# Second attention's last key tile in two column halves, with the order of the last layer changed to match

## The diff under test

The last key tile is taken out of the loop over blocks and worked through twice, for the left 512 query columns and then for the right ones (`score_half`, `weigh_half`, `exp_half`, `attend_half`). The left half's sums are copied out, turned, divided, turned back and projected between operations of the right half (`sums_out`, `turn_sums`, `divide_heads`, `turn_heads`, `turned_out`, `project`). The layer norm computes the first half's coefficients before the second half's projection is added (`prompt`). The fill products `keep_clock(WARM[3])` are left out. In the last layer two more `softmax_adj` tiles stand ahead of the f1/f2 products (four, where two stood), the copy of caT goes behind two scaled rho tiles of ScalarE, features 5 to 7 and the base additions get other places in VectorE's order, and `scaled_sums` and `elu_exp` other places in ScalarE's.

```diff
     use(3, "pv", 1)
 
-    BLOCKS = [(j, g) for j in range(T) for g in range(2)]
+    LAST = T - 1
+    BLOCKS = [(j, g) for j in range(LAST) for g in range(2)]
     HG = H // 2
     for j, g in BLOCKS:
         for h in range(HG * g, HG * g + HG):
             use(h % 2, "score", j, h)
     for k in range(NH):
-        use(k, "oN", k)
-    for k in range(NH):
-        use(2 + k, "oT", k)
-    for k in range(NH):
-        use(k, "wo", k)
-    use(0, "hT", 3)
+        for h in range(H):
+            use(h % 2, "score", LAST, h, k)
+    use(3, "hT", 3)
     use(2, "ca")
     use(3, "f12")
...
-        E0 = T * H
-        W0 = T * H + T
+        EXPS = LAST * H + NH * H
+        E0 = LAST * H
+        W0 = LAST * H + T
...
-            def normalise(k, src):
+            def normalise(k, src, between=None):
                 for t in range(LN_ACT):
+                    if t == HT and between:
+                        between()
                     if t % HT == 0:
...
-            for k in range(NH):
-                u = wait_full(act, "pv", 1)
+            def exp_half(k, h):
                 c = slice(k * HALF, (k + 1) * HALF)
-                ins = nc.scalar.activation(hT[:, c], u[:, c], ACT.Copy)
+                r = ring[:, (LAST * H + h) % RING, c]
+                wait_read(act, "score", LAST, h, k)
+                nc.scalar.activation(r, r, ACT.Exp).then_inc(weights, 1)
+
+            def sums_out(k, g):
+                c = slice(k * HALF, (k + 1) * HALF)
+                if k == 0:
+                    act.wait_ge(pv_ready, g + 1)
+                else:
+                    wait_full(act, "pv", g)
+                ins = nc.scalar.activation((tmpT, hT)[g][:, c], U[2 + g][:, c], ACT.Copy)
                 if k == 0:
                     ins.then_inc(pv_half, 1)
                 else:
-                    freed(ins, "pv", 1)
+                    freed(ins, "pv", g)
+
+            def turned_out(k):
+                act.wait_ge(heads_turned, k + 1)
+                src = (U[2][:, 0:HALF], U[0][:, HALF:N])[k]
+                nc.scalar.activation(hT[:, k * HALF:(k + 1) * HALF], src, ACT.Copy).then_inc(heads_out, 1)
 
             def exp_adj(j):
                 act.wait_ge(d_ready, j + 1)
-                act.wait_ge(tile_used, E0 + j - RING + 1)
+                wait_full(act, "pv", j // HG)
                 nc.scalar.activation(ring[:, j, :], adjT[:, j, :], ACT.Exp).then_inc(weights, 1)
 
             def penalty(j):
-                act.wait_ge(weights, E0 + j + 1)
+                act.wait_ge(weights, EXPS + j + 1)
                 nc.scalar.activation(adjT[:, j, :], adjT[:, j, :], ACT.Exp, scale=PENALTY).then_inc(k_ready, 1)
 
+            for h in range(H):
+                exp_half(0, h)
+            exp_half(1, 0)
+            sums_out(0, 0)
+            sums_out(0, 1)
+            for h in range(1, 5):
+                exp_half(1, h)
+            turned_out(0)
+            exp_half(1, 5)
+            exp_half(1, 6)
+            sums_out(1, 0)
+            exp_half(1, 7)
+            sums_out(1, 1)
             exp_adj(0)
-            for k in range(NH):
-                u = wait_full(act, "oT", k)
-                freed(nc.scalar.activation(hT[:, k * HALF:(k + 1) * HALF], u[:, 0:HALF], ACT.Copy), "oT", k)
-            for j in range(1, 4):
-                exp_adj(j)
-            normalise(3, x)
-            to_sbuf_halves(hT, "hT", 3)
+
+            def second_turn():
+                turned_out(1)
+                exp_adj(1)
+                act.wait_ge(turned, 1)
+                nc.scalar.activation(hT[:, 0:HALF], U[3][:, 0:HALF], ACT.Copy).then_inc(half_out, 1)
+                for j in range(2, 4):
+                    exp_adj(j)
+
+            normalise(3, x, between=second_turn)
+            u = wait_full(act, "hT", 3)
+            freed(nc.scalar.activation(hT[:, HALF:N], u[:, HALF:N], ACT.Copy), "hT", 3)
             for j in range(4, T):
                 exp_adj(j)
...
-            act.wait_ge(tile_used, W0)
-            freed(nc.scalar.activation(caT[:, :], U[2][:, :], ACT.Copy), "ca")
             for h in range(H3):
                 for j in range(T):
-                    if h >= 2 and j == 0:
+                    if (h, j) == (0, 2):
+                        act.wait_ge(tile_used, W0)
+                        freed(nc.scalar.activation(caT[:, :], U[2][:, :], ACT.Copy), "ca")
+                    if h >= 2 and j == 3:
                         elu_exp(h - 2)
                     scaled_rho(h, j)
-                    if h and j == 5:
-                        scaled_sums(h - 1)
+                if h:
+                    scaled_sums(h - 1)
...
-            pe.wait_ge(tile_used, T * H - HG)
-            pe.sem_inc(full[uses["pv", 0][0]], 1)
-            attend(len(BLOCKS) - 1, 0)
-            attend(len(BLOCKS) - 1, 1)
-            pe.wait_ge(tile_used, T * H)
-            pe.sem_inc(full[uses["pv", 1][0]], 1)
-            for k in range(NH):
-                u = wait_free("oN", k)
+
+            def score_half(k, h):
+                u = wait_free("score", LAST, h, k)
+                filled(pe.matmul(u[:, HALF:N], ks[0:KS + 1, h, LAST * P:], half(qs[0:KS + 1, h, :], k), start=True, stop=True),
+                       "score", LAST, h, k)
+
+            def attend_half(k, g):
+                pe.wait_ge(weights, LAST * H + k * H + (g + 1) * HG)
+                for h4 in range(HG):
+                    h = HG * g + h4
+                    last = pe.matmul(U[2 + g][32 * h4:32 * h4 + 32, k * HALF:(k + 1) * HALF], va[:, LAST, h, :],
+                                     half(ring[:, (LAST * H + h) % RING, :], k),
+                                     start=False, stop=True, tile_position=(0, 32 * h4), skip_group_check=True)
+                if k == 0:
+                    last.then_inc(pv_ready, 1)
+                else:
+                    filled(last, "pv", g)
+
+            def turn_sums(k):
                 for g, src in ((0, tmpT), (1, hT)):
-                    if k == 0 and g == 1:
-                        pe.wait_ge(pv_half, 1)
+                    if k == 0:
+                        pe.wait_ge(pv_half, g + 1)
                     else:
                         made("pv", g)
                     for t in range(HT):
                         n = k * HT + t
-                        last = pe.transpose(u[:, g * HALF + t * P:g * HALF + (t + 1) * P], src[:, n * P:(n + 1) * P], ident[:, :])
-                filled(last, "oN", k)
-            for k in range(NH):
-                u = wait_free("oT", k)
-                made("oN", k)
+                        last = pe.transpose(U[g][:, t * P:(t + 1) * P], src[:, n * P:(n + 1) * P], ident[:, :])
+                last.then_inc(heads_in, 1)
+
+            def turn_heads(k):
+                dst = (U[2][:, 0:HALF], U[0][:, HALF:N])[k]
+                pe.wait_ge(heads_ready, k + 1)
                 for t in range(HT):
-                    last = pe.transpose(u[:, t * P:(t + 1) * P], hN[:, k * HT + t, :], ident[:, :])
-                filled(last, "oT", k)
-            for k in range(NH):
-                u = wait_free("wo", k)
-                made("oT", k)
+                    last = pe.transpose(dst[:, t * P:(t + 1) * P], hN[:, k * HT + t, :], ident[:, :])
+                last.then_inc(heads_turned, 1)
+
+            def project(k):
+                dst = (U[3][:, 0:HALF], U[1][:, HALF:N])[k]
+                pe.wait_ge(heads_out, k + 1)
                 for t in range(HT):
                     n = k * HT + t
-                    last = pe.matmul(u[:, t * P:(t + 1) * P], hT[:, n * P:(n + 1) * P], wT[:, 4, :], start=True, stop=True)
-                filled(last, "wo", k)
-
-
-            keep_clock(WARM[3])
-            def softmax_adj(j):
+                    last = pe.matmul(dst[:, t * P:(t + 1) * P], hT[:, n * P:(n + 1) * P], wT[:, 4, :], start=True, stop=True)
+                last.then_inc(wo_ready, 1)
+
+            for h in range(H):
+                score_half(0, h)
+                if h in (2, 3):
+                    attend(len(BLOCKS) - 1, h - 2)
+                if h == 6:
+                    attend_half(0, 0)
+            for h in range(H):
+                score_half(1, h)
+                if h == 2:
+                    attend_half(0, 1)
+                if h == 5:
+                    turn_sums(0)
+                    attend_half(1, 0)
+                    turn_heads(0)
+            project(0)
+            attend_half(1, 1)
+            turn_sums(1)
+
+            def softmax_adj(j, ks=(0, 1)):
                 u = wait_free("ca") if j == 0 else U[uses[("ca",)][0]]
-                pe.wait_ge(weights, E0 + j + 1)
-                for k in range(NH):
+                pe.wait_ge(weights, EXPS + j + 1)
+                for k in ks:
                     last = pe.matmul(half(u, k), hN[:, j, :], half(ring[:, j, :], k), start=(j == 0), stop=(j == T - 1),
                                      skip_group_check=True)
```

(120 more changed lines are left out.)

## The computation

```python
h = relu(layernorm(x))                                   # third layer
q, k, v = heads(h @ W_q.T), heads(h @ W_k.T), heads(h @ W_v.T)
scores = q k^T / sqrt(HD) + adj * W_e                     # per head
attn = softmax(where(adj, scores, -inf), axis=-1)
x = x + concat(attn v) @ W_o.T
h = relu(layernorm(x))                                   # fourth layer
coefs_adj = softmax(adj, axis=-1)
for each of 4 heads:
    fts = h @ W;  f1 = fts @ w1 + b1;  f2 = fts @ w2 + b2
    coefs = alpha * softmax(leaky_relu(f1[:, None] + f2[None, :], 0.2) + bias_mat) + (1 - alpha) * coefs_adj
    out += elu(coefs @ fts + bias + h) / 4
x = x + out
```

## Where the time went without the edit

| what | before |
|---|---|
| time, median of 3 runs | 333.31 us (332.82 to 333.7) |
| time of the profiled execution | 332.75 us |
| its span, slowest core (all cores) | 331.0 us (329.0 to 331.0) |
| TensorE matmul busy | 290.8 us, 88% |
| VectorE busy | 256.2 us, 77% |
| ScalarE busy | 228.5 us, 69% |
| GpSimd busy | 108.6 us, 33% |
| mean granted TensorE clock by core | 0.982 to 0.992 |

### Its profile

The page is one execution under the profiler, slowest core; times in us unless marked ns, Lnnn a source line. Parts: engine busy times, 40 slices in busy tenths (PEclk is TensorE's granted clock), DMA queues, the critical chain, the costliest instruction groups (busy, mean ns, idle before and its releaser), DMA issues.

```text
span 331.0 us, 4421 instructions; the slowest of 8 cores (329.0 to 331.0 us)
## 1 busy us (share of the span) xinstructions
PE 290.8 (88%) x1638; PEld 166.4 (50%) x1638; DVE 256.2 (77%) x419; ACT 228.5 (69%) x276; POOL 108.6 (33%) x60
## 2 busy tenths in 40 slices
PE   5898999898999899887787877879999959999993
PEld 5354855753443345611111111147544839999993
DVE  2329777857899999999999999956335758797986
ACT  1847886237998885688888888856687516778742
POOL 2698300200000000457798779952910000000000
PEclk9799999999999999999999999999999996999999
DMA  6999300003899200000000000000014000000001
GB/s 189 320 332 342 113 1 2 0 1 140 146 128 128 30 4 0 5 0 0 2 1 0 0 3 0 1 0 2 0 67 190 0 0 2 2 1 2 1 2 63
DMA packets 6730, 18.37 MB, mean 56 GB/s; under 512 B 786, under 2 KB 1202, under 8 KB 6706
## 3 DMA queue, kind: packets, MB, share of 16 engines
q1 hardware_dynamic: 6708, 18.09, 21.0%
HBM read 15.95 MB, written 2.13 MB: 55 GB/s over the span
## 4 chain that ended last, share of the span: by engine, by line
PE 37%; DVE 35%; issue 10%; DMA 6%; ACT 5%; SPq 4%; POOL 2%; DVEq 1%; POOLq 0%
PE U L753 9%; PE U L622 9%; DVE ring L1054 7%; DVE ring L1106 6%; PE U L869 6%; DVE U L1060 6%; DMA adjN<-adj_rows 6%; PE U L818 4%; DVE ring L1196 3%; PE U L824 2%; PE U L865 2%; SPq L341 2%; ACT adjN L587 2%; SPq L339 2%; POOL stat L390 2%
## 5 line engine op out<-in xcount | busy, mean ns | idle before, releaser
L1106 DVE SCALAR_TENSOR_TENSOR ring<-pm,col,U 128x1024 f32<-128x1024 f32 x64 | 77.7, 1276 | 3.6 <-PE U L622 3.6
L525 ACT ACTIVATE ring<-ring 128x1024 f32<-128x1024 f32 x64 | 67.7, 1058 | 14.1 <-DVE ring L1106 7.9
L869 PE MATMUL U<-stacks,ring 128*128 128x129 f32 x512 | 61.2, 284 | 4.2 <-DVE ring L1196 4.2
L869 PEld LDWEIGHTS U<-stacks,ring 128*128 128x128 f32 x512 | 60.7, 200 | 6.4 <-DVE ring L1196 5.4
L404 POOL TENSOR_SCALAR m<-adjT 128x1024 f32<-128x1024 f32 x8 | 29.1, 3632 | 69.7 <-DVE mneg L1070 68.5
L622 PE MATMUL U<-stacks 97*128 97x512 bf16 x128 | 37.5, 384 | 14.7 <-DVE ring L1106 14.0
L452 ACT ACTIVATE ring<-U 128x1024 bf16<-128x1024 f32 x48 | 45.4, 1029 | 6.3 <-DVE mx L1052 3.5
L737 PE MATMUL U<-adjN,misc 128*128 128x512 bf16 x128 | 35.8, 379 | 2.6 <-DVE mx L1060 2.6
L753 PE MATMUL U<-ring,va 128*32 128x512 f32 x256 | 33.9, 604 | 1.5 <-ACT ring L525 1.5
L639 PE MATMUL U<-adjT,hN 128*128 128x512 f32 x64 | 31.9, 623 | 3.4 <-ACT hN L447 3.4
L622 PEld LDWEIGHTS U<-stacks 97*128 97x128 bf16 x128 | 7.3, 97 | 53.1 <-DVE ring L1106 51.1
(11 more groups left out here) (165 smaller groups left out, 394.0 us busy)
## 6 DMA issues: line engine op xcount, KB each, us to landing
adjT<-adj_cols SPq DMA_DIRECT2D x8, 512.0 KB, 10.8
adjN<-adj_rows SPq DMA_DIRECT2D x8, 512.0 KB, 17.8
stacks<-scratch_qk_parts SPq DMA_DIRECT2D x12, 256.0 KB, 12.7
scratch_qk_parts<-misc SPq DMA_DIRECT2D x2, 768.0 KB, 4.8
misc<-scratch_rho SPq DMA_DIRECT2D x3, 512.0 KB, 4.2
late_sb<-late SPq DMA_DIRECT2D x1, 906.0 KB, 19.2
xin<-x_tiles SPq DMA_DIRECT2D x2, 256.0 KB, 3.4
ring<-w_rows SPq DMA_DIRECT2D x1, 512.0 KB, 19.4
```

Source lines behind the costliest of these rows:

```text
L525: nc.scalar.activation(ring[:, n % RING, :], ring[:, n % RING, :], ACT.Exp).then_inc(weights, 1)
L869: return pe.matmul(acc_of(h, t), ring[:, j, t * P:(t + 1) * P], vals[:, j, h, :], start=(j == 0 and t in (0, 3, 6)), stop=(j == T - 1), sk ...
L1106: ins = V.scalar_tensor_tensor(ring[:, n % RING, :], pm[:, bass.ds(sign[h] + (j % 2) * 2 * N, N)], wabs[:, h:h + 1], u[:, :], ALU.mult, AL ...
```

## A guess before measuring

Bound by a serial chain, then TensorE: 7.0 us gained in head 0 less 1.5 for a later rho transpose gives 5.5, about 4 after an even-chance 3.2 us clock loss; 329.5 us predicted, between 326.0 and 334.0.

## Timing with the edit

About level: a run takes 0.33% less time than it did.

The changed kernel takes 332.61 us (median of 10 runs), the kernel before 333.31 (median of 10): the ratio is 0.9967, with a 95% interval of 0.9954 to 0.9979. So it is faster, by 0.3%; the forecast was 329.5 us. (Some executions had one die or both at a lower granted clock, 0.81, for a long stretch; the ratios leave them out, and in the first four experiments, where every execution had such a die, those of the kernel before too, stretches from the start of the last key tile on are compared, where the clock was whole again.)

A forecast was written before the change was run, and what follows sets the result against it.

The forecast's parts named there:

- The last key tile ends 5 to 6 us later: Last key tile on VectorE: half operations, starving and the first half's tail make its last score tile end 5 to 6 us later.
- Half operations: VectorE in the last key tile: two half-width operations take longer than one whole; sixteen add about 1 us.
- starving behind attend units: Last key tile: attend units of about 1.06 us ahead of score halves starve VectorE's two buffers, about 2 us together.
- the turned sums and the division: Last key tile: the first half's transposes and division sit inside it and add 2.5 us.
- The f1/f2 products start 14.2 us after it: TensorE after the last score tile: f1/f2 start 14.2 us later, against 18.4 before, with four softmax_adj products done, not two.
- the rho transpose came 2.5 us later: Rho transpose, ahead of the last layer's heads: forecast to come about 1.5 us later than its 241.93 us before.
- Head 0 starts about 15 us after the rho transpose, since features 7 wait: Between rho transpose and heads: features 7 wait nearly 3 us for VectorE, so head 0 still starts about 15 us later.
- The heads give 7.0 us, all in head 0: Last layer's head 0: spread base additions and an earlier VectorE start cut it from 24.8 to 17.8 us, 7.0 off.
- one fall of the clock, an even chance, 1.6 us off the gain: TensorE at features 7: the new wait may lower the clock, costing 3.2 us; taken as about even.
- a way to a slower kernel: Ahead of the last layer: VectorE starves longer, removed fill leaves TensorE idle, the clock falls; about 336 us, slower chance 0.17.
- 7.0 - 1.5 - 1.6 = 3.9: Whole forecast gain: head 0's 7.0 us, less 1.5 for the later rho transpose and 1.6 for the even-chance clock fall.
- The net forecast without falls, 5.5 us: Last key tile to end: head 0's 7.0 us less the rho transpose's 1.5 gives 5.5 us off, without clock loss.

The follow-up runs named there:

- the first four experiments: Kernel before with the new heads' order alone, 345.62 us; changed kernel with that order put back, 358.55; with 20 fill products, 352.87; with 24 more, 351.87; kernel before 353.09.

## Afterwards

### Why the prediction was wrong

The main cause of the outcome: the change is two changes of opposite sign, and the one that costs costs most on the core that sets the time. The order of work in the heads of the last layer, alone in the kernel before, shortened the stretch from the last key tile's start to the end from 124.5 to 118.0 us. The rest of the change (the column halves, the tail built around them, the new order ahead of the heads, and the old fill products left out) cost 2.9 us of this at full clock (120.9) and 6.1 us on a core whose clock fell twice (124.1). The time is that of the slowest of eight cores, and so 332.61 us instead of 333.31. With fill products sized to the gaps, and nothing else, the changed kernel took 329.3 us. How the 2.9 us are shared among the parts of the rest was not run apart, but for one product of the adjacency's softmax: moved back behind the f1/f2 products, it gave 0.7 us.

Point by point:

- **The last key tile ends 5 to 6 us later.** Right: it takes 15.7 us instead of 10.0. Half operations cost 1.4 us (forecast 1), starving behind attend units 2.1 (forecast 2), the turned sums and the division 2.4 (forecast 2.5).
- **The f1/f2 products start 14.2 us after it.** Too early: 15.1 us at full clock, 16.5 and 16.7 on the two cores whose clock fell ahead of them. So the rho transpose came 2.5 us later at full clock (15.65 - 9.96 + 15.10 - 18.25), and 4.0 and 4.1 on those two, where 1.5 was forecast.
- **Head 0 starts about 15 us after the rho transpose, since features 7 wait.** Right at full clock: 15.2 us, with a wait of 2.94 us, before 14.9 with two products more of work. When one product was put back there, the wait shrank to 1.23 us and the stretch stayed at 15.2.
- **The heads give 7.0 us, all in head 0.** Right for the core it was read from, the slowest before: there head 0 took 25.0 us and now takes 18.0. On the cores whose clock fell once in it, head 0 had taken 23.5 to 23.7 us, and 22.0 on the one where it did not fall. The forecast left out a wait for VectorE ahead of the last three tiles of the last head, 2.03 us on the core without a fall and 0.6 to 0.7 on the others, which ended too. With it the heads give 6.3 us against the core without a fall, 6.4 to 6.6 against those with one, and 7.9 against the slowest. So of the 3.0 us that the low clock cost in head 0 of the slowest core about half had come back ahead of those last tiles, where TensorE then waited less for VectorE.
- **The step that failed: one fall of the clock, an even chance, 1.6 us off the gain.** In the profiled execution it fell behind the 2.94 us wait on five of eight cores, at 1.4 to 1.7 us each, and in the second half's turn on two, at 1.4 and 1.6 us; both of those had the other fall too, which makes 3.1 and 3.2 us. The fall in the turn was only named as part of a way to a slower kernel. An average over cores is the wrong sum: in seven of the eight executions with both dies at full clock some core had a mean clock of 0.978 or 0.979, with spans of 329.5 to 331.0 us, and in each of them such a core was the slowest. In the eighth none had, and it took 331.64 us, the least. The slowest core there had a span of 329.9 us at a mean clock of 0.993, so it was late for a reason other than these falls, which no trace shows.

Added up on the core that came last to the last key tile, from its start to the end: 6.6 us gained in the heads, 2.9 lost ahead of them at full clock and 3.1 by the clock leave 0.6 (124.7 to 124.1 us), where 7.0 - 1.5 - 1.6 = 3.9 was forecast. That core came there 0.6 us later than the last one before (206.8 against 206.2 us), and so the slowest span stayed where it was, 330.9 us instead of 331.0. The net forecast without falls, 5.5 us, was 3.6 at the best core; most of the difference is the 1.0 us by which the rho transpose was put too early and the 0.7 us by which the heads gave less against a core without a fall.

That the same gap brings the clock down on some cores only fits what the Trainium skill states, in TensorE: Matmul & The Clock Gate, "What's actually happening": the gate goes by how busy the engine has recently been and watches it in a rhythm of its own, not in step with the kernel. No run here shows that rhythm. The runs show falls in the wait of 2.9 us or more or right behind it on 18 of 24 cores, and on none of 16 with that wait filled.

### What to carry to other kernels

Split a change that has two parts and time them apart: here one was worth 6.5 us and the other cost 3 to 6, and together they looked like nothing. A gap of TensorE costs more than its length if the clock falls behind it and TensorE sets the pace there (1.4 to 1.7 us a fall here), and with eight cores the unluckiest one is timed. Size fill products (products whose result nobody reads) to the gap by the record of one of them: with about twice as many as fit, they cost at least what they saved. Here a tile in halves on two buffers starved the engine behind it wherever other work stood between two halves, so count those waits (2.1 us here) and the larger number of instructions before counting what runs inside.

### What the hardware showed that was not expected

A low clock where another engine sets the pace can be nearly free: in the kernel before it fell in the heads on seven of eight cores. Six of these took 67.0 to 67.2 us there, against 66.9 without a fall; the seventh, whose clock stayed low for longer, took 68.5. One fall cost 1.4 to 1.7 us in the changed kernel, where TensorE's own work was next in line. Merged rows of the chain don't tell this apart; the windows and the other cores do.
